# Fan-in and second norm run as one pipeline over batches, and the turns and projections of the second attention take another order

**Profiler page.** The page is one execution under the profiler, slowest core; times in us unless marked ns, Lnnn a source line. Parts: engine busy times, 40 slices in busy tenths (PEclk is TensorE's granted clock), DMA queues, the critical chain, the costliest instruction groups (busy, mean ns, idle before and its releaser), DMA issues. The chain is left out here.

```text
span 7025.0 us, 217286 instructions
## 1 busy us (share of the span) xinstructions
PE 6574.1 (94%) x88874; PEld 4491.9 (64%) x88874; DVE 5676.7 (81%) x7594; ACT 5133.4 (73%) x4274; POOL 347.9 (5%) x385
## 2 busy tenths in 40 slices
PE   8869999999999999999999999999999687899978
PEld 6746666666666666666666666666666465555555
DVE  3269999999999999999999999999998443555545
ACT  2149998998999899899989989998997121444431
POOL 0011111000000000000000000000000000000000
PEclk8789999999999999999999999999999555999988
DMA  2011110110111011011101101110110000000000
GB/s 64 28 34 36 42 35 26 40 39 26 36 41 38 25 38 41 25 36 41 36 26 37 43 24 35 42 39 25 37 42 21 3 0 3 14 28 14 28 32 7
DMA packets 111190, 215.05 MB, mean 31 GB/s; under 512 B 20081, under 2 KB 32732, under 8 KB 109727
## 3 DMA queue, kind: packets, MB, share of 16 engines
q1 hardware_dynamic: 106396, 188.43, 8.9%
q0 software_dynamic: 576, 9.44, 0.4%
q10 hardware_dynamic: 3278, 3.44, 0.2%
HBM read 175.19 MB, written 21.36 MB: 28 GB/s over the span
## 5 line engine op out<-in xcount | busy, mean ns | idle before, releaser
L1357 PE MATMUL l_score<-l_unit,l_sel 128*32 128x288 f32 x67584 | 4301.7, 408 | 64.9 <-DVE l_unit L1073 38.4
L1204 ACT ACTIVATE l_unit<-l_q,l_xdup 128x2304 f32<-128x2304 f32 x1920 | 4118.5, 2209 | 107.9 <-PE l_score L1357 71.4
L1357 PEld LDWEIGHTS l_score<-l_unit,l_sel 128*32 128x32 f32 x67584 | 2805.9, 109 | 1412.4 <-issue 340.1
L1073 DVE TENSOR_SCALAR l_unit<-l_q,l_xdup 128x2304 f32<-128x2304 f32 x2304 | 3232.6, 1411 | 61.0 <-PE l_score L1357 58.4
L1115 DVE SCALAR_TENSOR_TENSOR l_wide_acc<-l_row,l_minus_k,l_wide_acc 128x576 f32<-128x576 f32 x1512 | 1219.2, 809 | 0.0
L1994 DVE TENSOR_REDUCE mq_mx<-mq_wide 128x1 f32<-128x576 f32 (+1 forms) x320 | 240.4, 751 | 251.2 <-PE mq_wide L2163 251.1
L937 POOL TENSOR_TENSOR l_vbs<-l_vb,l_bvb 128x64 f32<-128x64 f32 x288 | 213.0, 740 | 3655.5 <-PE l_score L1381 3517.4
L1228 ACT ACTIVATE l_e<-l_e,l_vb 128x576 f32<-128x576 f32 x288 | 222.9, 774 | 180.7 <-DVE l_e L1126 166.7
L2086 ACT ACTIVATE mq_p<-mq_wide,mq_nmx 128x576 f32<-128x576 f32 (+1 forms) x320 | 233.9, 735 | 143.3 <-DVE mq_nmx L1996 142.1
L1236 ACT COPY l_at<-l_turn 128x512 f32<-128x512 f32 x288 | 167.0, 580 | 163.0 <-PE l_score L1381 142.1
L2076 ACT COPY mq_pt<-mq_turned 128x512 f32<-128x512 f32 (+1 forms) x160 | 87.0, 544 | 235.3 <-PE mq_turned L2177 235.3
(11 more groups left out here) (340 smaller groups left out, 4613.1 us busy)
## 6 DMA issues: line engine op xcount, KB each, us to landing
l_row<-q_scratch SPq DMA_DIRECT2D x512, 288.0 KB
q_scratch<-l_signed_q SPq DMA_DIRECT2D x72, 144.0 KB, 4.1
fno_w_modes<-in_f_modes POOLq DMA_DIRECT2D x4, 2304.0 KB, 9.5
mq_cr<-ctx_scratch SPq DMA_DIRECT2D x8, 1152.0 KB, 5.4
ctx_scratch<-mq_c_out SPq DMA_DIRECT2D x8, 1024.0 KB, 4.3
fno_lhs<-fno_spec SPq DMA_DIRECT2D x32, 72.0 KB, 2.2
fno_lhs<-fno_spec ACTq DMA_DIRECT2D x32, 72.0 KB, 2.3
ctx_scratch<-mq_c_out SPq DMA_DIRECT2D x8, 128.0 KB, 4.2
```

The costliest lines, as they stand in the source:

```text
L1073: nc.vector.tensor_scalar(unit[:, (KEYS * p + g) % RING, :, :].rearrange("p a t -> p (a t)"), q[:].rearrange("p a t -> p (a t)"), xdup[:, ...
L1204: nc.scalar.activation(unit[:, (KEYS * p + g) % RING, :, :].rearrange("p a t -> p (a t)"), q[:].rearrange("p a t -> p (a t)"), ACT.Relu, b ...
L1357: last = mm(score[32 * j:32 * j + 32, 2 * (p % 3) + half, 0:288], sel[:, j, 15 - g:47 - g], unit[:, (KEYS * p + g) % RING, j, 288 * half:2 ...
```

**Starting point.**

| what | before |
|---|---|
| time, median of three runs | 7031.52 us (7030.0 to 7037.33) |
| time of the profiled execution | 7026.94 us |
| its span in the profile | 7025.0 us |
| TensorE busy | 6574.1 us (94%) |
| VectorE busy | 5676.7 us (81%) |
| ScalarE busy | 5133.4 us (73%) |
| fan-in and second norm, 5434.38 to 5556.40 us | 122.02 us |
| one reciprocal of 128x640 in the fan-in's gate | 4.15 us |
| one load of a ScalarE function table in the second norm | 1.28 us |

**Task.**

```python
# end of the first attention; bf + bb: values gathered by query and by key
o = (bf + bb).sum(axis=2).reshape(b, t, d)
y = o * jax.nn.sigmoid(1.702 * o)
y = y @ fanin_w.T + fanin_b
return x + y
...
h = h + _L0_attn_ref(_layernorm(h, axis=-1), ...)
h = h + _L0_ffn_ref(_layernorm(h, axis=-1), ...)
h = h + _L1_attn_ref(_layernorm(h, axis=-1), ...)
...
# second attention: 8 heads of queries, one set of keys and values
scores = jnp.einsum('bhsd,bdt->bhst', q, k) * scale
attn = jax.nn.softmax(scores, axis=-1)
ctx = jnp.einsum('bhst,btd->bhsd', attn, v)
ctx = ctx.transpose(0, 2, 1, 3).reshape(b, H * KD, s)
out = jnp.einsum('bcp,oc->bop', ctx, Wo)
```

**Modification.**

`fanin_norm_stage` takes the place of `fanin_stage` and of the second of the four calls of `norm_stage`. Both halves of `o` are accumulated in one PSUM bank per batch; gate, turn, projection, sum, norm and second turn of a batch follow, and a batch is started in each iteration while earlier ones are at later steps. The squares are taken by ScalarE. In `mqa_stage` the last block of a step's probabilities is turned one step later, ahead of parts a and b; its copy goes from VectorE to ScalarE; the turns back stand behind the context matmuls; three projections move by two steps in twenty, one part of the output projection by two.

```diff
+    PIECES = [(0, 0, 128, 0, 0), (1, 0, 128, 128, 0), (2, 0, 64, 256, 0), (2, 64, 128, 0, 1), (3, 0, 128, 64, 1), (4, 0, 64, 192, 1)]
+    C = 5
...
         @block.vector
+            def gated(b):
+                k = b % 2
+                v.wait_ge(s_e, b + 1)
+                nc.vector.tensor_scalar(den[:, k, :], ex[:, k, :], 1.0, None, ALU.add).then_inc(s_den, 1)
+                v.wait_ge(s_den, b + 1)
+                nc.vector.reciprocal(gate[:, k, :], den[:, k, :]).then_inc(s_gate, 1)
+                v.wait_ge(s_gate, b + 1)
+                if b >= 2:
+                    v.wait_ge(s_t, b - 1)
+                nc.vector.tensor_tensor(y[:, k, :], o[:, k, 0:C * S], gate[:, k, :], ALU.mult).then_inc(s_y, 1)
+
+            def added(b):
                 v.wait_ge(s_out, b + 1)
+                nc.vector.tensor_tensor(res[:, rows(b), :], res[:, rows(b), :], out[:, b % 2, 0:C * S].rearrange("p (c f) -> p c f", c=C), ALU.add).then_inc(s_res, 1)
+                v.wait_ge(s_res, b + 1)
+                nc.vector.tensor_reduce(total[:, rows(b)], res[:, rows(b), :], AX, ALU.add).then_inc(s_sum, 1)
+                v.wait_ge(s_sum, b + 1)
+                nc.vector.tensor_scalar(mean[:, rows(b)], total[:, rows(b)], 1.0 / S, None, ALU.mult).then_inc(s_mean, 1)
+                v.wait_ge(s_mean, b + 1)
+                nc.vector.tensor_tensor(xn[:, rows(b), 0:S], res[:, rows(b), :], mean[:, rows(b), None].broadcast_to([128, C, S]), ALU.subtract).then_inc(s_cen, 1)
+
+            def variance(b):
+                v.wait_ge(s_sq, b + 1)
+                nc.vector.tensor_reduce(var[:, rows(b)], sq[:, b % 2, :, :], AX, ALU.add).then_inc(s_var, 1)
+
+            def normed(b):
+                v.wait_ge(s_std, b + 1)
+                nc.vector.reciprocal(rstd[:, rows(b)], std[:, rows(b)]).then_inc(s_rstd, 1)
+                v.wait_ge(s_rstd, b + 1)
+                nc.vector.tensor_tensor(xn[:, rows(b), 0:S], xn[:, rows(b), 0:S], rstd[:, rows(b), None].broadcast_to([128, C, S]), ALU.mult).then_inc(s_xn, 1)
+
+            for t in range(B + 4):
+                if 0 <= t - 2 < B:
+                    added(t - 2)
+                if t < B:
+                    gated(t)
+                if 0 <= t - 2 < B:
+                    variance(t - 2)
+                if 0 <= t - 3 < B:
+                    normed(t - 3)
...
         @block.scalar
+            for t in range(B + 5):
+                if t < B:
+                    act.wait_ge(s_o, t + 1)
+                    nc.scalar.activation(ex[:, t % 2, :], o[:, t % 2, 0:C * S], ACT.Exp, scale=-1.702).then_inc(s_e, 1)
+                b = t - 1
+                if 0 <= b < B:
+                    act.wait_ge(s_t, b + 1)
...
+                    nc.scalar.copy(yt[0:S, b % 2, :], turned[0:S, 0:T]).then_inc(s_yt, 1)
+                b = t - 2
+                if 0 <= b < B:
+                    act.wait_ge(s_cen, b + 1)
...
+                    nc.scalar.activation(sq[:, b % 2, :, :], xn[:, rows(b), 0:S], ACT.Square).then_inc(s_sq, 1)
+                    act.wait_ge(s_var, b + 1)
+                    nc.scalar.activation(std[:, rows(b)], var[:, rows(b)], ACT.Sqrt, bias=eps[:, 0:1], scale=1.0 / S).then_inc(s_std, 1)
+                b = t - 4
+                if 0 <= b < B:
+                    act.wait_ge(s_xturn, b + 1)
+                    nc.scalar.copy(xt[0:S, b, :], x_turned[0:S, 0:T]).then_inc(s_xt, 1)
...
         @block.tensor
+            for t in range(B + 5):
+                if t < B:
+                    k = t % 2
+                    if t >= 2:
+                        pe.wait_ge(s_y, t - 1)
+                    for c in range(C):
+                        n = chunk(c)
+                        mm(o[0:n, k, S * c:S * c + S], o_key_t[:, t, 128 * c:128 * c + n], fold[:], start=True, stop=False, skip_group_check=True)
+                        for c_, p0, p1, at, half in PIECES:
+                            if c_ == c:
+                                i = mm(o[p0:p1, k, S * c:S * c + S], o_query_t[:, t, at:at + p1 - p0], ident[:, S * half:S * half + S], start=False, stop=True,
+                                       tile_position=(0, p0), skip_group_check=True)
+                    i.then_inc(s_o, 1)
+                b = t - 2
+                if 0 <= b < B:
+                    pe.wait_ge(s_yt, b + 1)
                     if b >= 2:
+                        pe.wait_ge(s_res, b - 1)
+                    for c in range(C):
+                        n = chunk(c)
+                        i = mm(out[0:n, b % 2, S * c:S * c + S], yt[:, b % 2, 128 * c:128 * c + n], w[:], start=True, stop=True)
+                    i.then_inc(s_out, 1)
+                b = t - 1
+                if 0 <= b < B:
+                    pe.wait_ge(s_y, b + 1)
...
+                        i = turn(turned[0:S, 128 * c:128 * c + n], y[0:n, b % 2, S * c:S * c + S], ident[0:n, 0:n])
                     i.then_inc(s_t, 1)
+                b = t - 4
+                if 0 <= b < B:
+                    pe.wait_ge(s_xn, b + 1)
...
+                        i = turn(x_turned[0:S, 128 * c:128 * c + n], xn[0:n, C * b + c, 0:S], ident[0:n, 0:n])
+                    i.then_inc(s_xturn, 1)
...
-    OUTS = {11: (0, (0, 1, 2)), 14: (1, (3, 4))}
-    PROJECT = {1: "q01", 6: "kv", 16: "q23"}
+    OUTS = {11: (0, (0, 1, 2)), 16: (1, (3, 4))}
+    PROJECT = {3: "q01", 8: "kv", 18: "q23"}
...
         m = n - LAG
+        if 0 <= m - 1 < STEPS:
+            t_order.append(("last", m - 1))
         if 0 <= m < STEPS:
             t_order += [("a", m), ("b", m)]
...
-        if 0 <= m < STEPS:
-            t_order.append(("last", m))
...
+            def copy_last(m):
+                t0, t1, r = chunk(m)
+                act.wait_ge(s_turn, t_at["last", m] + 1)
+                nc.scalar.copy(pt[:, m // 5 % 2, 8, t0:t1], bank_of(("last", m))[:, 0:r]).then_inc(s_ta, 1)
+
...
                 m = n - LAG
+                if 0 <= m - 1 < STEPS:
+                    copy_last(m - 1)
                 if 0 <= m < STEPS:
                     copy_a(m)
...
                     scores(n)
                 m = n - LAG
+                if 0 <= m - 1 < STEPS:
+                    turn_last(m - 1)
                 if 0 <= m < STEPS:
                     turn_main(0, m)
                     turn_main(1, m)
-                if back_of(n):
-                    turn_back(*back_of(n))
                 work = group_of(n)
                 if work:
                     context(*work)
+                if back_of(n):
+                    turn_back(*back_of(n))
                 if out_of(n):
                     project_out(*out_of(n))
-                if 0 <= m < STEPS:
-                    turn_last(m)
...
+        fanin_norm_stage(nc, d, res, xn, xt, o_query_t, o_key_t, ident)
+        slice_stage(nc, d, res, xn, xt, ident)
         norm_stage(nc, 1, norms, res, xn, xt, ident)
-        slice_stage(nc, d, res, xn, xt, ident)
+        mqa_stage(nc, d, res, xt, ctx_dram, ident)
         norm_stage(nc, 2, norms, res, xn, xt, ident)
-        mqa_stage(nc, d, res, xt, ctx_dram, ident)
-        norm_stage(nc, 3, norms, res, xn, xt, ident)
         moe_stage(nc, d, res, xt)
```

More of the change, by code:

```diff
@@ L1406, in _, with fanin_norm_stage @@
                     posts(B - 1, P, g)
[L1409 to L1414, removed]
+def fanin_norm_stage(nc, d, res, xn, xt, o_query_t, o_key_t, ident):
+    PIECES = [(0, 0, 128, 0, 0), (1, 0, 128, 128, 0), (2, 0, 64, 256, 0), (2, 64, 128, 0, 1), (3, 0, 128, 64, 1), (4, 0, 64, 192, 1)]
+    C = 5
     with ExitStack() as ctx:
@@ L1420, in sem @@
             return ctx.enter_context(nc.semaphore("fan_" + n))
[L1422 to L1425, removed]
-        out = ctx.enter_context(nc.psum_tensor("fan_out", [128, 2, 512], F32))
@@ L1427, in fanin_stage @@
-        s_w = sem("w"); s_one = sem("one"); s_back = sem("back"); s_key = sem("key_part"); s_o = sem("o"); s_e = sem("e"); s_d = sem("denominator"); s_y = sem("y")
-        s_t = sem("t"); s_yt = sem("yt"); s_out = sem("out"); s_res = sem("res")
+        w = sb("w", [65, S]); fold = sb("fold", [128, S]); eps = sb("eps", [128, 1])
+        ex = sb("ex", [128, 2, C * S]); den = sb("den", [128, 2, C * S]); gate = sb("gate", [128, 2, C * S]); y = sb("y", [128, 2, C * S]); yt = sb("yt", [65, 2, T])
@@ new lines, in fanin_norm_stage @@
+        total = sb("total", [128, ROWS]); mean = sb("mean", [128, ROWS]); var = sb("var", [128, ROWS]); std = sb("std", [128, ROWS]); rstd = sb("rstd", [128, ROWS])
+        sq = sb("sq", [128, 2, C, S])
+        o = ctx.enter_context(nc.psum_tensor("fan_o", [128, 2, 512], F32))
+        out = ctx.enter_context(nc.psum_tensor("fan_out", [128, 2, 512], F32))
+        turned = ctx.enter_context(nc.psum_tensor("fan_turned", [128, 1024], F32))
+        x_turned = ctx.enter_context(nc.psum_tensor("fan_x_turned", [128, 1024], F32))
@@ L1429, in fanin_stage, with rows @@
```

(94 more changed lines are left out.)

**Effect.** Change in run time: -1.2%.

The kernel after the change takes 6943.74 us in the median of four runs (6941.21 to 6944.41), beside 7030.76 us for the kernel before (7020.88 to 7037.33). The ratio is 0.9877, with a 95% interval of 0.986 to 0.9894: 87 us, or 1.2%, faster. The profiled execution after has a span of 6942.1 us, 82.9 us less than before.

The account below looks back on a forecast made before the run. The prediction took TensorE as the bound in the fan-in and saw only its waits to win in the second attention. From 7031.5 us it took 26 for fan-in and norm and 23 for attention: about 6982 us, 6952 to 7006 in 8 of 10.

Parts of the forecast that it names:

- The pipeline's sum: Fan-in and second norm: eight batches at 9.9 us of TensorE work, 79, plus 3 ahead and 14 behind: 96 us, 26 less.
- TensorE sets the pace, at half clock, and table loads and reciprocal stay under it: New fan-in stage: TensorE needs 9.9 us a batch at half clock; VectorE some 6 and ScalarE some 5 stay below.
- half of the projections' 31.6 us of waits: Second attention: moved projections find their exponentials done, but the light steps they leave still wait; half counted, 15 us less.
- The turns back, 16.5 us by their wait: Second attention: the turns back wait 16.5 us for ScalarE's copy, which the context matmuls will cover.
- The copies that go to ScalarE: Second attention: copies moved to ScalarE may give back 8 us of the gain, leaving 23 less together.
- the way to slower: Second attention: second last turn waits for ScalarE's copy, 0.4 us in 160 steps, 64 us; time about 7053; slower, chance 0.05.

**Why the prediction was wrong.**

The direction was right and the range missed: it forecast 6982 us, 6952 to 7006, and 6943.74 was measured, 87 us under the kernel before instead of 49. Main cause of the outcome: TensorE, which has the most work in both stretches, did about the same work before and after and lost most of its waits. In fan-in and second norm its idle time fell from 47.0 to 6.5 us, which shortened the stretch from 122.02 to 78.33 us. With only the sum in one bank it was 109.64 us; the other 31 of the 43.7 us came with the rest of the new stage, in which batches run over each other and three waits of together 29.8 us between the phases are gone. In the second attention 38.0 us went; with nothing but the places of three projections and one part of the output projection moved, 30.8 of them were gone.

Of the 38 us by which the forecast was too high, 18 are the fan-in (26 forecast, 43.7 measured) and 15 the attention (23 and 38.0). The rest is outside of the two stretches and in the difference between the profiled executions and the medians.

- *The pipeline's sum, "79 us for eight batches, 3 ahead and some 14 behind, 96 in all": this step failed.* It counted TensorE's whole work for eight batches and then a tail that holds part of the same work. The eight iterations took 60.8 us, from 5443.12 to 5503.94, since the first ones lack the later rounds, and in the 15.4 us that follow TensorE was busy for 11.04. Counted once, 79 and the idle 4 of the tail and 2 of the start are 85. The remaining 7 us are operations that were dearer when read one by one in the old kernel: a batch's sum of both halves took 4.40 us instead of 4.90, and the first batch's, at full clock, 2.56. (In two other runs of the same stage the first batch went at half clock, and the stage took 80.1 and 80.2 us.)
- *TensorE sets the pace, at half clock, and table loads and reciprocal stay under it: right.* The granted clock was 0.50 through 58.26 us in which TensorE was busy without a gap, VectorE for 35.06 and ScalarE for 26.17. ScalarE loaded its function tables 11 times (16 were forecast), at 1.283 us, 14.1 us in all, off the path. The Trainium skill's page "ScalarE: Activation LUTs" (section "Table sets: the hidden batching unit") advises to do all calls of one set of functions before those of the next; this stage changes between two sets 11 times, and the trace shows no wait of TensorE for it.
- *In the attention, half of the projections' 31.6 us of waits, 15, and nothing else from moving them: this step failed, too.* The 15 were near: by the medians of the step times the steps concerned shrank by 2.6 us a batch, some 18 us. Two gains stood at nothing in the sum. The output's second part cost 1.65 us in a full step and costs 0.53 in a light one, which has less for TensorE to do: some 8 us in all. And the clock had fallen to 0.50 at five of 20 projections behind such waits, which made them 3.63 to 4.39 us long instead of 2.3: 7.9 us, of which some 5 come on top of the medians. With the places alone changed the stretch fell from 846.28 to 815.52 us.
- *The turns back, 16.5 us by their wait: too large.* With only the new kernel's turns back put ahead of the context matmuls again the stretch grew by 11.4 us, and their wait was 9.1.
- *The copies that go to ScalarE give back 8 of the gain; in the way to slower, 0.4 us in all 160 steps, 64: the mechanism was there, the size smaller.* The kernel with the places alone (815.52 us) and the one with everything but the late turns back (819.62 us) differ by the last turn, ahead and copied by ScalarE: 4.1 us dearer, little more than chance between two profiles. Underneath, the turns of the probabilities' parts a and b, the second of which waits for that copy, took 181.9 us in all instead of 158.2: 23.7 dearer, not 64. Against that, the wait for VectorE's copy that the last turn had at the end of a step is gone. What the last turn ahead is worth with the turns back late was not measured: no run had them late without it.
- These three steps, -30.8, +4.1 and -11.4 us, lead from one kernel to the other, so their sum is the 38.0 by construction and proves nothing. In another order the shares differ: with the old places in the new kernel the stretch was 842.50 us, so without the new places everything else gave 3.8 us, and with them 7.3 (two profiles of the same attention differ by up to 3). What does stand by itself is that the new attention behind the old fan-in took 807.51 us, as against 808.25: the two parts of the change don't need each other.

**What to carry to other kernels.**

Where one engine's busy time in a stage is known and it stays the limit, a pipeline's time is that busy time once, plus the idle time of its start and its end: work in the tail is not to be added again. A wait's length is not yet what its removal gives (16.5 us of waits gave 11.4 here), and what it is worth to move work depends on both steps: move it from a step that has to wait to one that has already waited, and look at how long each then is. And where waits are short and the work behind them long, look at the granted clock behind the wait before pricing it.

**What the hardware showed that I had not expected.**

TensorE stayed at 0.50 of its clock, which is 1.2 GHz, through 58.26 us of float32 matmuls of 64 columns and turns without a single gap, right after a first batch at 0.97. In the attention of the kernel before, a wait of 1.44 us in otherwise full work was followed by 3.4 us at 0.50 at one projection, and by 1.00 throughout at 15 of 20. The traces show these cases, and no run here shows what decides between them.
